# Order of three engines and of their signals within the head groups of two graph-attention layers

**Profiler page.** The page is one execution under the profiler, slowest core; times in us unless marked ns, Lnnn a source line. Parts: engine busy times, 40 slices in busy tenths (PEclk is TensorE's granted clock), DMA queues, the critical chain, the costliest instruction groups (busy, mean ns, idle before and its releaser), DMA issues.

```text
span 2547.5 us, 33343 instructions
## 1 busy us (share of the span) xinstructions
PE 1987.3 (78%) x14568; PEld 1080.6 (42%) x14568; DVE 528.1 (21%) x891; ACT 522.5 (21%) x978; POOL 261.0 (10%) x373
## 2 busy tenths in 40 slices
PE   9999999999768566557767766665667779899777
PEld 5753377335565222223333422222247437365343
DVE  6037710674353000000000000000033300000121
ACT  0159710894230000000000000000022111111100
POOL 1227700572000000000000000000000000000000
PEclk9999999999779877888888977877776799999979
DMA  5520022000504999999999999999930599897932
GB/s 193 136 112 1 1 112 112 1 1 1 223 1 170 428 428 430 429 430 429 427 429 428 428 429 427 411 429 424 429 159 0 246 428 373 348 420 302 380 141 88
DMA packets 80344, 686.67 MB, mean 270 GB/s; under 512 B 42953, under 2 KB 42953, under 8 KB 43346
## 3 DMA queue, kind: packets, MB, share of 16 engines
q1 hardware_dynamic: 80210, 684.67, 64.9%
HBM read 683.86 MB, written 0.79 MB: 269 GB/s over the span
## 4 chain that ended last, share of the span: by engine, by line
PE 49%; DMA 33%; ACT 10%; DVE 5%; issue 2%; SPq 1%; POOL 0%; DVEq 0%; ACTq 0%; POOLq 0%
DMA ring<-in_weights 17%; DMA late<-in_weights 16%; PE ps L637 8%; ACT ps L1497 5%; PE ps L1011 4%; PE ps L1022 3%; PE ps L1214 3%; PE ps L1190 3%; PE ps L950 3%; PE ps L776 2%; PE ps L1174 2%; PE ps L1231 2%; ACT late L1472 2%; PE ps L790 1%; PE ps L756 1%
## 5 line engine op out<-in xcount | busy, mean ns | idle before, releaser
L1011 PE MATMUL ps<-ring,scratch 128*32 128x256 f32 x3120 | 243.4, 460 | 160.9 <-DMA ring<-in_weights 160.9
L1824 DVE TENSOR_TENSOR scratch<-ps,qTs 128x1024 f32<-128x1024 f32 x192 | 231.2, 1222 | 204.2 <-ACT ps L1497 202.2
L1011 PEld LDWEIGHTS ps<-ring,scratch 128*32 128x32 f32 x3120 | 107.7, 129 | 293.3 <-DMA ring<-in_weights 203.1
L1955 DVE TENSOR_TENSOR scratch<-scratch,ps 128x128 f32<-128x128 f32 x96 | 27.7, 288 | 918.0 <-ACT scratch L1593 918.0
L1497 ACT ACTIVATE ps<-ps,bgr 128x1024 f32<-128x1024 f32 x192 | 204.8, 1084 | 30.4 <-PE ps L776 28.8
L776 PE MATMUL ps<-late 64*128 64x512 f32 x768 | 199.5, 624 | 10.8 <-DVE scratch L1824 9.7
L1011 PE MATMUL ps<-late,scratch 128*32 128x256 f32 x1488 | 121.7, 477 | 81.8 <-DMA late<-in_weights 72.5
L1593 ACT ACTIVATE scratch<-ps 128x128 f32<-128x128 f32 x96 | 26.6, 277 | 765.7 <-PE ps L1011 765.7
L1022 PE MATMUL ps<-ring,scratch 128*32 128x384 f32 x1040 | 136.7, 626 | 23.8 <-ACT scratch L1595 23.8
L552 POOL TENSOR_TENSOR scratch<-scratch 128x512 f32<-128x512 f32 x96 | 121.7, 1268 | 301.0 <-DVE scratch L1824 294.7
L532 POOL TENSOR_TENSOR late<-late,mask 32x256 f32<-32x256 f32 x192 | 113.4, 606 | 61.2 <-ACT late L1444 53.1
(11 more groups left out here) (337 smaller groups left out, 2456.8 us busy)
## 6 DMA issues: line engine op xcount, KB each, us to landing
ring<-in_weights SPq DMA_DIRECT2D x197, 2304.0 KB, 21.6
late<-in_weights SPq DMA_DIRECT2D x91, 2304.0 KB, 21.1
qTs<-in_qT SPq DMA_DIRECT2D x32, 96.0 KB, 3.0
x<-in_x SPq DMA_DIRECT2D x1, 768.0 KB, 4.5
out<-x SPq DMA_DIRECT2D x1, 768.0 KB, 3.6
sm<-in_small SPq DMA_DIRECT2D x1, 347.0 KB, 5.0
bgr<-in_small SPq DMA_DIRECT2D x16, 0.8 KB
scratch<-in_edges SPq DMA_DIRECT2D x1, 51.0 KB, 1.9
```

The costliest lines, as they stand in the source:

```text
L1011: last = mm(ps[32 * j:32 * j + 32, 0, 0:2 * P], xe[par][:, 3 * part + kk, :], unit(u)[:, b:b + 2 * P], start=part == 0 and kk == 0, stop=p ...
L1824: tt(prod(c)[:, bs, :, :], ps[:, b:b + 2, :].rearrange("p a (i n) -> p a i n", n=NB), q_re[:, c % 4, c // 4, :].rearrange("p (b i) -> p b ...
```

**Old kernel.**

| | before |
|---|---|
| median of 3 runs | 2560.45 us (2551.92 to 2561.39) |
| the profiled execution | 2549.09 us |
| its span | 2547.5 us |
| TensorE busy (matmuls) | 1987.3 us, 78% |
| VectorE busy | 528.1 us, 21% |
| ScalarE busy | 522.5 us, 21% |
| GpSimd busy | 261.0 us, 10% |
| mean DMA rate | 270 GB/s |
| mean granted clock of TensorE | 0.881 of full |

**Reference program.**

```python
hh = h.reshape(n, H, D)
ft = jnp.einsum('nhd,ed->nhe', hh, W_fc)
a1 = jnp.einsum('nhd,hd->nh', ft, attn_l)
a2 = jnp.einsum('nhd,hd->nh', ft, attn_r)
e = jax.nn.leaky_relu(a1[src] + a2[dst], negative_slope=NEG_SLOPE)
m = jax.ops.segment_max(e, dst, num_segments=n)
ee = jnp.exp(e - m[dst])
denom = jax.ops.segment_sum(ee, dst, num_segments=n)
alpha = ee / denom[dst]
agg = jax.ops.segment_sum(alpha[:, :, None] * ft[src], dst, num_segments=n)
res = jnp.einsum('nhd,ed->nhe', hh, W_res)
return jax.nn.relu((res + agg).reshape(n, H * D))
```

**Modification.** TensorE: the wait for the residual's copy (`res_ready`) moves from ahead of the first `turn` to ahead of the first `collect`; the last group's `rows` moves from behind group 0 to behind head 0's `collect`; `turn` waits for the exponentials of its own head. ScalarE: the activation that loads the Exp table goes ahead of the first `destinations`; the exponentials signal by head; the order of `exponential`, `destinations`, the residual's copy and `copy_turned` is new, with each `destinations` earlier against the turned copies. VectorE: the turned copy of group g stands within group g+2, ahead of its maxima; before it stood behind the maxima of group g+1.

```diff
--- before.py
+++ after.py
@@ -886,9 +886,9 @@
                 natural(1, "res")
                 rows(2)
                 pe.wait_ge(sem("a2_ready"), n + 1)
-                pe.wait_ge(sem("res_ready"), n + 1)
 
                 def turn(h):
+                    pe.wait_ge(sem("att_exp"), n * HEADS + h + 1)
                     if h >= 2:
                         pe.wait_ge(*copied(n, h - 2))
                     for sh in range(NH):
@@ -907,16 +907,16 @@
                     last.then_inc(sem("head_done"), 1)
 
                 for gi in range(HEADS // HG):
-                    G = n * (HEADS // HG) + gi
-                    if gi == 1:
-                        rows(3)
-                    pe.wait_ge(sem("att_exp"), G + 1)
                     h = gi * HG
                     turn(h)
                     for q in range(HG):
                         if q + 1 < HG:
                             turn(h + q + 1)
+                        if h + q == 0:
+                            pe.wait_ge(sem("res_ready"), n + 1)
                         collect(h + q)
+                        if h + q == 0:
+                            rows(3)
 
             gat(0, 2)
 
@@ -1544,7 +1544,7 @@
                         for dh in range(NH):
                             last = A(att(gi)[:, q, dh, :], att(gi)[:, q, dh, :], ACT.Exp,
                                      bias=hm[:, gi % 2, 1, q, dh:dh + 1])
-                    last.then_inc(sem("att_exp"), 1)
+                        last.then_inc(sem("att_exp"), 1)
 
                 def copy_turned(gi):
                     for h in range(gi * HG, gi * HG + 2):
@@ -1554,6 +1554,7 @@
                         A(att_T(h).rearrange("p a b -> p (a b)"), ps[:, 2 + h % 2, :], ACT.Copy
                           ).then_inc(sem("wT_a"), 1)
 
+                A(hm[:, 1, 2, 0, 0:1], epst[:, 0:1], ACT.Exp)
                 act.wait_ge(sem("a2_ready"), n + 1)
                 destinations(0)
                 act.wait_ge(sem("ft_done"), n + 1)
@@ -1562,13 +1563,16 @@
                              nat(h).rearrange("p a (b e) -> p a b e", e=HE), ACT.Copy)
                 last.then_inc(sem("ft_ready"), 1)
                 destinations(1)
+                exponential(0)
+                destinations(2)
                 act.wait_ge(sem("res_done"), n + 1)
                 A(view(qflat, 0, 2 * NH, HD), ps[:, 4:8, 0:HD], ACT.Copy).then_inc(sem("res_ready"), 1)
-                A(hm[:, 1, 2, 0, 0:1], epst[:, 0:1], ACT.Exp)
-                for gi in range(NG):
+                copy_turned(0)
+                exponential(1)
+                destinations(3)
+                copy_turned(1)
+                for gi in (2, 3):
                     exponential(gi)
-                    if gi + 2 < NG:
-                        destinations(gi + 2)
                     copy_turned(gi)
 
             gat(0, 2)
@@ -1873,11 +1877,11 @@
                     link(stt(sf, sf, 0.2, sf, ALU.mult, ALU.max))
                     link(tt(s, s, far[:, :, :].unsqueeze(1).to_broadcast([P, HG, NH, N]), ALU.add))
                     if gi >= 2:
-                        v.wait_ge(sem("att_exp"), n * NG + gi - 1)
+                        copy_turned(gi - 2)
+                        v.wait_ge(sem("att_exp"), n * HEADS + (gi - 1) * HG)
                     link(red(m[:, 0, :, :], s, AX.X, ALU.max))
                     ts(m[:, 1, :, :], m[:, 0, :, :], -1.0, None, ALU.mult).then_inc(sem("hmax_ready"), 1)
-                    if gi:
-                        copy_turned(gi - 1)
+                copy_turned(NG - 2)
                 copy_turned(NG - 1)
                 v.wait_ge(sem("res_ready"), n + 1)
                 t = view(scratch, 0, NH, 2, HD)
```

**Estimate beforehand.** The prediction took the handing round between three engines, ending at VectorE's last turned copy with a fixed tail, as the bound. It expected 3 us plus 6 us, 9 us in all (0.35%): likeliest 2551.5 us, range 2543 to 2561.

**Effect.** Change in run time: -0.49%.

| | before | after |
|---|---|---|
| median | 2560.7 us (20 runs, 2551.92 to 2568.17) | 2548.2 us (20 runs, 2534.6 to 2558.35) |
| ratio to before | | 0.9951, 95% interval 0.9938 to 0.9964 |
| the profiled execution | 2549.09 us | 2534.6 us |
| its span | 2547.5 us | 2533.0 us |
| mean granted clock | 0.881 | 0.892 |

The change made the kernel 12.5 us faster, 0.49%. From the page of the kernel after: its span, and busy us (share) and instructions of each engine.

The account below looks back on a forecast made before the run.

Parts of the forecast that it names:

- its 9 us: Both attention layers: expected total gain, 3 us in the first and 6 us in the second, 0.35% of the time.
- No engine is full: Both attention layers: ScalarE, VectorE and TensorE hand groups of three heads round; the last turned copy sets the end, 732.71 in the first.
- The rows of group 3: Attention layers: these rows follow head 0 instead of all group 0's collection, moving from 715.79 to near 709.6 us.
- The last maxima: First attention layer, VectorE: with the rows earlier, these come near 720.5 us instead of 727.02.
- The table load: ScalarE ahead of the first rows: the 1.28 us Exp load goes into idle time, of which perhaps 0.7 us remains won.
- VectorE's copies: Attention layers: VectorE has its three passes of about 1.75 us ready, with no turned copy ahead of the next group's maxima.
- TensorE's clock: Attention layers: TensorE then decides; collecting passes and transposes take about 8.7 us a group at the lower clock, 4.9 at the higher.
- The branch: If 2.4 GHz holds from group 1: first layer's last copy near 727, 5.5 us earlier; second layer up to 9 us won.
- The 3 and 6 us: First and second attention layer: the part of the possible 5.5 and up to 9 us that was expected.
- The rival: TensorE at 1.2 GHz throughout both layers: first layer 3.3 us late, second no gain, about 2564 us; no separate chance given.

**Why the prediction was right, and where its sum was short.**

The kernel went from 2560.7 to 2548.2 us (ratio 0.9951, 0.9938 to 0.9964). The forecast was 2551.5 us in a range of 2543 to 2561, so it named the way and held the time; its 9 us were 12.5 measured and 14.5 in the traced layers. A layer is timed here from the start of ScalarE's first `destinations` to the start of the last turned copy on VectorE, in one traced execution of each kernel: 41.28 and 44.96 us before, 36.52 and 35.19 after.

**The main cause.** TensorE computes the score rows of the last head group behind head 0 and no longer behind all three heads of group 0. ScalarE's next stage (`destinations` of group 3), which stands ahead of the turned copies of group 1 and the exponentials of group 2 in its program, then starts 19.19 us into each layer in place of 24.36 and 25.43. With only that one placement put back, the kernel took 2556.76 us, ratio to before 0.9994 (0.9972 to 1.0015): the rest of the change brought nothing measurable without it. The clock works through the same point. The old order does group 0's collections at 1.2 GHz (sixteen passes in 3.51 us), so the rows behind them came later still, and in the traced second layer it ran at 1.2 GHz from about 1924 us to the end, where the new one had a granted clock of 1.00. How much of the gain is order and how much is clock is not settled. The mean granted clock of all executions goes with the time: 0.877 before and 0.877 with that placement put back, 0.884 after.

**What limits the layers.** The prediction said that no engine is full there, that three engines hand each group round, that the last turned copy on VectorE with a fixed tail sets the end, and that the weight queue doesn't absorb a gain. The DMA share in both layers is 0.00, and of the 14.5 us in the traced layers 12.5 us are seen in the medians (9.2 to 15.9 by the interval), so no loss on the way to the end is seen. "No engine is full" fails where the clock is low: in the second layer before, TensorE was recorded busy for all of 1924 to 1934 at 0.50.

**The rows of group 3.** The prediction followed the rows of group 3 forward once they stand behind head 0. It put the start of `destinations` on them near 709.6 us of the span, 18.2 us into the first layer (it called the 715.79 of before the writing of the rows, which is ScalarE's stage; TensorE writes them from 712.88); it was 19.19 us, as the rows themselves ran at 1.2 GHz (2.87 us). The last maxima were forecast 29.1 us in and came at 28.5 us. The step was right within about 1 us.

**The table load and the first collection.** The prediction gave the Exp table load ahead of the first `destinations` perhaps 0.7 us. The first collection came 0.98 and 2.04 us earlier. With late rows and VectorE's copies as before, this remainder of the change left the time at 0.9992 of before (0.9972 to 1.0012), so at the end nothing of it can be seen. The load takes 1.28 us in every trace here; the Trainium skill, page "ScalarE: Activation LUTs", section "What ACT_TABLE_LOAD costs", has about 1283 ns for the instruction, which agrees.

**VectorE's copies.** The prediction had VectorE with no turned copy ahead of the next group's maxima. In fact the copy still stands ahead of the maxima pass and only behind the two passes before it (714.43 us for the copy, 716.82 for the maxima of group 2), and TensorE waited 1.31 and 1.42 us for the copy of group 1. With VectorE's copies alone put back one group the layers took 38.70 us each, 5.7 us more in all, of which 1.6 us lie behind the last exponentials, in transposes and collections at 1.2 GHz, but the time (2550.73 us) can't be told from that of the whole change.

**The term that was mis-sized: TensorE's clock.** The prediction gave a branch in which the denser order holds 2.4 GHz from group 1 on (5.5 us in the first layer, up to 9 in the second) and then counted only 3 + 6 us. The branch came nearly whole: 4.76 and 9.77 us. The 3 and 6 us came from no working, so that the time still fell into the range owes something to its width. In the second layer 6.0 of the 9.77 us lie in the last two groups, where sixteen collecting passes took 3.51 us before and 2.05 us after. That the clock was a cause and no bystander is shown by the old order with useless products in TensorE's waits: its layers fell from 41.28 and 44.96 to 37.55 and 38.95 us, and the kernel took 2542.83 us (0.9924, 0.9903 to 0.9944), by the median a larger gain than the whole reordering's. With its group of 8.7 us at the lower clock and 4.9 at the higher the prediction was also long: from one turned copy to the next the last group took 7.7 and 4.6 us. And its 5.5 us for a last copy near 727 should be 5.7 (732.71 - 727). The Trainium skill, page "TensorE: Matmul & The Clock Gate", section "Part 1: The HAM clock gate", says that the gate has two rates, full and half, set by how busy the array has been recently; the traces agree on the two rates, as the steady stretches read in these layers are at 1.00 or 0.50. On recent activity they don't agree if it is read from the busy records: with rows and copies both put back TensorE was recorded busy for all of 1920 to 1940 us and stayed at 0.50.

**The rival.** The prediction's strongest way to a slower kernel was TensorE at 1.2 GHz throughout both layers, limiting them, for 2564 us. It didn't come about. Its picture of the last groups was real: with rows and copies both put back, TensorE was busy for all of 1920 to 1940 at 0.50, and those groups took 7.7 us each.

**What stays open.** The old order with filled waits took 2542.83 us, some 8 us less than its traced layers explain. One execution of each kernel was traced, and the clock's part in a layer differs from pass to pass by 3 to 4 us (40.05 and 44.06 us in the two layers of one execution), so the traced layers of before may not be typical: that execution was 11.6 us below its kernel's median, and the one with filled waits 2.2 us above its own. Outside the two layers the traced executions differ by up to 15.6 us (2456.3 to 2471.9), more than the whole gain, so a layer's time and a kernel's time have to be compared with care. The new order with a filler (2545.6 us, layers 34.99 and 32.69 us) didn't show such a surplus. And since filling and reordering bring the same stages forward (the exponentials of group 3 start 35.79 and 36.03 us into the layers before, 30.80 and 31.73 with the old order filled, 30.69 and 29.35 in the new order), their shares don't add up to one split between order and clock.

**What to carry to other kernels.**

When engines hand small groups round, find the stage that stands ahead of other work in a waiting engine's program order and bring its input forward: here the score rows of one head group, 1.5 to 2.9 us of TensorE's work, moved ahead of two heads' work, was worth nearly all of a larger rewrite. Work out such a chain at both of TensorE's clocks before summing, since a saved wait may also win the clock for everything behind it; and test the clock by itself, by filling a wait with products that nobody reads. Other repairs of the same chain may show nothing until the first one is in (here the early table load and signals by head left the time at 0.9992 of before), so undo them one at a time from the finished version. And don't take one traced execution for the kernel: compare its time with the median first.

**What the runs showed of the hardware that was not expected.**

TensorE stayed at 1.2 GHz while its records, whose ends are modelled, had no idle time at all: 10.00 us busy of 10.00 at a granted clock of 0.50 in 1924 to 1934 us of the second layer before, and the same for 20 us on end with rows and copies both put back. Those are alternating transposes of 128x128 and collections of 65 columns. The same kinds of instructions ran at 1.00 after, with 8.08 us busy of 10.00. So a full busy column doesn't tell that the clock will come back; in these two stretches it stayed lost to the end of the layer.

Two layers of the same program in one execution can differ by 4 us by the clock alone: 40.05 and 44.06 us with the last group's rows put back to their old place, 43.42 and 39.63 us with that and one of TensorE's waits filled. Up to the turned copy of group 1 the two layers agree in each case (29.28 us in both, 29.27 in both); all of the difference lies in the last two groups, where the granted clock differed.
